# Attention for 16 rows of 8 heads: stacks and score maxima by quads of heads, one maximum in each of the 64 slots

## The edit

- The stacks of q and k are loaded by quads: heads 0 to 3 of a row at the middle of the row two before it, heads 4 to 7 at the start of the row before it. Each quad takes 12 transfers, half as large as before.
- The maxima of the next row stand one in each of the 64 slots, from slot 0 on. Their negated terms are made, stored and loaded in two parts: quad 0 at slot 34, quad 1 at slot 2 of the row that uses them (it is needed there at slot 32).
- The norm and the q and k work for the row after next move from slots 35 to 50 to slots 8 to 22.
- SyncE adds one to a semaphore of its own behind many of its waits.

```diff
@@ -405,16 +405,19 @@
         s_od = sem("out_copied_dve")
         s_ao = sem("norm_steps")
         s_poolstep = sem("pool_step")
+        s_spstep = sem("sync_step")
         block = ctx.enter_context(nc.Block())
 
         SLOTS = HEADS * TPB
         LAST = BATCH - 1
         MAXES = [("max", h, i) for h in range(HEADS) for i in range(TPB)]
         QK = [("turn",), ("q", 0), ("q", 1), ("q", 2), ("q", 3)]
-        LAG, END_MAXES = 7, 57
+        HQ = HEADS // QUAD
+        QUAD_SLOTS = SLOTS // HQ
+        QROWS = QUAD * TPB
         GROUPS = SLOTS // 2
-        NORM_SLOT = 35
-        QK_SLOTS = (37, 39, 40, 49, 50)
+        NORM_SLOT = 8
+        QK_SLOTS = (9, 11, 12, 21, 22)
 
         def place(slot):
 
@@ -426,6 +429,7 @@
             if b < LAST:
                 at[1][0].append(("v",))
             if b > 0:
+                at[2][0].append(("tops", 1))
                 for s, u in zip((4, 5, 6), (("out", 1), ("heads",), ("proj",))):
                     at[s][0].append(u)
             at[36][0].append(("out", 0))
@@ -433,26 +437,23 @@
                 for s, u in zip(QK_SLOTS, QK):
                     at[s][0].append(u)
             if b < LAST:
-                span = END_MAXES - LAG
-                for k in range(span):
-                    now = MAXES[k * len(MAXES) // span:(k + 1) * len(MAXES) // span]
-                    s = LAG + k
-                    at[s][1].extend(now)
-                at[END_MAXES][0].append(("tops",))
+                at[QUAD_SLOTS + 2][0].append(("tops", 0))
+                for s in range(SLOTS):
+                    at[s][1].append(MAXES[s])
             return at
 
         def row_of(use, b):
 
             if use in (("out", 1), ("heads",), ("proj",)):
                 return b - 1
-            if use[0] == "out":
+            if use[0] == "out" or use == ("tops", 1):
                 return b
             return b + (2 if use[0] in ("turn", "q") else 1)
 
         count = lambda plan: sum(len(before) + len(between) for before, between in plan)
         FULL = schedule(1)
 
-        START = [(use, 0) for use in QK + [("v",)]] + [(use, 1) for use in QK] + [(use, 0) for use in MAXES + [("tops",)]]
+        START = [(use, 0) for use in QK + [("v",)]] + [(use, 1) for use in QK] + [(use, 0) for use in MAXES + [("tops", 0), ("tops", 1)]]
 
         def use_base(b):
 
@@ -490,36 +491,82 @@
                 sp.wait_ge(s_split, r * 10 + (5 * n + 5))
                 sp.dma_start(part_rows[n], parts[n][:]).then_inc(s_pst, 16)
 
-            def load(r, n, dst):
-
-                sp.wait_ge(s_pst, r * 32 + (16 * n + 16))
-                for t, term in enumerate(TERMS):
-                    src = part_rows[n, :, term[n], :].rearrange("(h d) t -> d h t", d=HD)
-                    sp.dma_start(dst[t * HD:(t + 1) * HD, :, :], src).then_inc(s_stack, 16)
-
-            def stack(r, k, reused, more):
-                if reused:
-                    sp.wait_ge(s_score, (r - 1) * SLOTS)
-                load(r, 0, qs[k])
+            def go():
+                sp.sem_inc(s_spstep, 1)
+
+            def load(r, k, quad, first=False):
+
+                if not first:
+                    sp.wait_ge(s_stack, stacked(r, quad - 1))
+                    go()
+                heads = slice(quad * QUAD * HD, (quad + 1) * QUAD * HD)
+                for n, dst in enumerate((qs[k], ks[k])):
+                    for t, term in enumerate(TERMS):
+                        src = part_rows[n, heads, term[n], :].rearrange("(h d) t -> d h t", d=HD)
+                        sp.dma_start(dst[t * HD:(t + 1) * HD, quad * QUAD:(quad + 1) * QUAD, :], src).then_inc(s_stack, 16)
+
+            def maxima(r, k, quad, first=False):
+
+                rows = slice(quad * QROWS, (quad + 1) * QROWS)
+                sp.wait_ge(s_neg, (r * HQ + quad) * 4 + 4)
+                sp.dma_start(max_rows[:, quad * QROWS * P:(quad + 1) * QROWS * P].rearrange("j (u q) -> u j q", q=P),
+                             negp[rows]).then_inc(s_mst, 16)
+                sp.wait_ge(s_mst, (r * HQ + quad) * 16 + 16)
+                go()
+                if not first:
+                    sp.wait_ge(s_mld, (r * HQ + quad) * 16)
+                    go()
+                src = max_rows[:, quad * QROWS * P:(quad + 1) * QROWS * P].rearrange("j (h q) -> j h q", h=QUAD)
+                sp.dma_start(qs[k][KQ:KQ + 3, quad * QUAD:(quad + 1) * QUAD, :], src).then_inc(s_mld, 16)
+
+            def stacked(r, quad):
+                return r * 384 + 192 * (quad + 1)
+
+            def both(r):
+                store(r, 0)
+                sp.wait_ge(s_pst, r * 32 + 16)
+                go()
                 store(r, 1)
-                load(r, 1, ks[k])
-                sp.wait_ge(s_stack, r * 192 + 192)
+                sp.wait_ge(s_pst, r * 32 + 32)
+                go()
+
+            def row(b, k, more):
+
                 if more:
-                    store(r + 1, 0)
-
-                sp.wait_ge(s_neg, r * 4 + 4)
-                sp.dma_start(max_rows.rearrange("j (u q) -> u j q", q=P), negp[:]).then_inc(s_mst, 16)
-                sp.wait_ge(s_mst, r * 16 + 16)
-                sp.dma_start(qs[k][KQ:KQ + 3, :, :], max_rows.rearrange("j (h q) -> j h q", h=HEADS)).then_inc(s_mld, 16)
-
-            store(0, 0)
-            stack(0, 0, False, True)
-            stack(1, 1, False, True)
-            with sp.Fori(1, BATCH // 2 - 1) as i:
-                stack(i * 2, 0, True, True)
-                stack(i * 2 + 1, 1, True, True)
-            stack(LAST - 1, (LAST - 1) % 2, True, True)
-            stack(LAST, LAST % 2, True, False)
+                    sp.wait_ge(s_score, b * SLOTS)
+                    go()
+                    load(b + 1, 1 - k, 1)
+                maxima(b, k, 1)
+                if more == 2:
+                    sp.wait_ge(s_stack, stacked(b + 1, 1))
+                    go()
+                    both(b + 2)
+                    sp.wait_ge(s_score, b * SLOTS + QUAD_SLOTS)
+                    go()
+                    load(b + 2, k, 0)
+                if more:
+                    maxima(b + 1, 1 - k, 0)
+
+            both(0)
+            load(0, 0, 0, True)
+            load(0, 0, 1)
+            sp.wait_ge(s_stack, stacked(0, 1))
+            both(1)
+            load(1, 1, 0)
+            maxima(0, 0, 0, True)
+            load(1, 1, 1)
+            maxima(0, 0, 1)
+            sp.wait_ge(s_stack, stacked(1, 1))
+            both(2)
+            sp.wait_ge(s_score, QUAD_SLOTS)
+            load(2, 0, 0)
+            maxima(1, 1, 0)
+            with sp.Fori(0, (BATCH - 4) // 2) as i:
+                row(i * 2 + 1, 1, 2)
+                row(i * 2 + 2, 0, 2)
+            row(LAST - 2, (LAST - 2) % 2, 2)
+            row(LAST - 1, (LAST - 1) % 2, 1)
+            row(LAST, LAST % 2, 0)
 
         @block.gpsimd
         def _(pool):
@@ -594,7 +641,7 @@
                     if s == 1 and prev:
                         copy_out(b * 2 - 1, None, b * 10 + (20 if more else 10))
                     if s == SLOTS // 2 + 1:
-                        copy_out(b * 2, (base + outs[1]) * 2 + 2 if prev else None, None if prev else 20)
+                        copy_out(b * 2, (base + outs[1]) * 2 + 2 if prev else None, (b + 3) * 10 if more == 2 else BATCH * 10)
                     for use in plan[s][0] + plan[s][1]:
                         consume(u, use, 1 - k if use[0] == "v" else None)
                         u = u + 1
@@ -623,22 +670,22 @@
                 if kind in ("turn", "v", "heads"):
                     return
                 if kind == "tops":
+                    cols = slice(use[1] * QROWS, (use[1] + 1) * QROWS)
+                    no = r * HQ + use[1]
                     dve.wait_ge(s_free[0], u)
                     dve.wait_ge(s_free[1], u)
-                    nc.vector.tensor_tensor(top[:, 0:HEADS * TPB], tops[:, 0, :], tops[:, 1, :],
-                                            ALU.max).then_inc(s_top, 1)
-                    st = Steps(s_neg, r * 4)
+                    nc.vector.tensor_tensor(top[:, cols], tops[:, 0, cols], tops[:, 1, cols], ALU.max).then_inc(s_top, 1)
+                    st = Steps(s_neg, no * 4)
                     dve.wait_ge(s_ready, u * 2 + 2)
                     if reused:
-                        dve.wait_ge(s_mst, r * 16)
-                    nc.vector.tensor_scalar(neg[:], work[0:HEADS * TPB, 0:P], -1.0, None,
-                                            ALU.mult).then_inc(s_free[0], 1)
+                        dve.wait_ge(s_mst, (no - 1) * 16)
+                    nc.vector.tensor_scalar(neg[cols], work[cols, 0:P], -1.0, None, ALU.mult).then_inc(s_free[0], 1)
                     dve.wait_ge(s_free[0], u + 1)
                     dve.sem_inc(s_free[1], 1)
-                    st.link(dve, nc.vector.tensor_copy(negp[:, 0, :], neg[:]))
-                    st.link(dve, nc.vector.tensor_tensor(neg[:], neg[:], negp[:, 0, :], ALU.subtract))
```

(16 more changed lines are left out.)

## What the kernel has to compute

```python
B, N, C = (16, 1024, 128)        # the batch of this program; 8 heads of 16
q = _rope(q, n, HEAD_DIM)        # [b, 8, 1024, 16]
k = _rope(k, n, HEAD_DIM)
attn = jnp.einsum('bhqd,bhkd->bhqk', q, k) * SCALE
attn = jax.nn.softmax(attn, axis=-1)
out = jnp.einsum('bhqk,bhkd->bhqd', attn, v)
out = jnp.transpose(out, (0, 2, 1, 3)).reshape(b, n, c)
return out @ Wproj.T + bproj
```

## Baseline

| | us |
|---|---|
| median of 3 runs (lowest, highest) | 11511.12 (11504.69, 11531.71) |
| the profiled execution | 11522.43 |
| its span | 11520.7 |
| TensorE matmul busy | 8918.4 (77%) |
| VectorE busy | 5920.0 (51%) |
| ScalarE busy | 5434.3 (47%) |
| reductions of the maxima, L656 | 1278.1 (x2048, 683 ns each) |
| exp, L593 | 1037.0 (x1024, 1024 ns each) |

### One profiled run, no edit

One profiled execution on the slowest core, in us unless ns is written; L12 is line 12 of the kernel. 1 busy time (PEld: TensorE's weight loads), 2 busy tenths in 40 slices (PEclk: granted clock), 3 DMA queues, 4 the chain that ended last, 5 costly groups with the idle time before them and its releaser, 6 DMA issues. The chain is left out here.

```text
span 11520.7 us, 139139 instructions
## 1 busy us (share of the span) xinstructions
PE 8918.4 (77%) x45074; PEld 5500.9 (48%) x45281; DVE 5920.0 (51%) x8912; ACT 5434.3 (47%) x9698; POOL 3400.4 (30%) x2514
## 2 busy tenths in 40 slices
PE   5578888888899931677777777777777759999999
PEld 4412222222376620455555555555555546666666
DVE  2266666656322122677677777777777752222222
ACT  1124444444411210666666666666666653333333
POOL 7611100111133045344444444444444430000000
PEclk6579999989866975888888888888888889999999
DMA  2221122222000222000000000000000000000000
GB/s 87 58 36 28 26 34 32 34 34 34 10 18 14 70 66 62 1 4 4 5 4 5 4 5 4 5 4 5 4 5 1 4 22 8 9 7 9 7 9 8
DMA packets 211249, 227.32 MB, mean 20 GB/s; under 512 B 29193, under 2 KB 163505, under 8 KB 210248
## 3 DMA queue, kind: packets, MB, share of 16 engines
q1 hardware_dynamic: 182008, 169.50, 7.0%
q0 software_dynamic: 28672, 50.72, 1.5%
HBM read 139.32 MB, written 88.87 MB: 20 GB/s over the span
## 5 line engine op out<-in xcount | busy, mean ns | idle before, releaser
L1845 ACT ACTIVATE m_weighed<-m_stage,m_ct 128x256 f32<-128x256 f32 x3584 | 1420.9, 480 | 652.3 <-PE m_stage L2104 650.7
L593 ACT ACTIVATE a_pt<-a_score 128x1024 f32<-128x1024 f32 x1024 | 1037.0, 1024 | 1324.6 <-PE a_score L770 1321.3
L1998 DVE TENSOR_TENSOR_SCAN m_hb<-m_da,m_u 128x1024 f32<-128x1024 f32 x640 | 1463.2, 2286 | 362.7 <-ACT m_da L1863 230.2
L656 DVE TENSOR_REDUCE a_tops<-a_work 128x1 f32<-128x512 f32 x2048 | 1278.1, 683 | 430.3 <-PE a_work L743 415.0
L2104 PE MATMUL m_stage<-g_ident,m_hb 128*128 128x128 f32 x7168 | 1180.3, 301 | 205.5 <-ACT m_weighed L1845 149.0
L1974 DVE TENSOR_TENSOR m_u<-m_work,m_dtx 128x1024 f32<-128x1024 f32 x896 | 1102.5, 1231 | 380.0 <-PE m_work L2132 246.5
L2119 PE MATMUL m_y<-g_ident,m_weighed 128*128 128x128 f32 x7168 | 1161.1, 292 | 137.0 <-ACT m_weighed L1845 129.4
L1863 ACT ACTIVATE m_da<-m_dt,m_decay 128x511 f32<-128x511 f32 (+2 forms) x2048 | 1193.3, 673 | 28.2 <-POOL m_dtx L1691 28.2
L2119 PEld LDWEIGHTS m_y<-g_ident,m_weighed 128*128 128x128 f32 x7168 | 910.6, 151 | 487.0 <-ACT m_weighed L1845 231.9
L2104 PEld LDWEIGHTS m_stage<-g_ident,m_hb 128*128 128x128 f32 x7168 | 927.3, 155 | 434.8 <-ACT m_weighed L1845 295.4
L2374 DVE SCALAR_TENSOR_TENSOR t_h<-t_down,t_comb,t_h 128x128 f32<-128x128 f32 x1024 | 288.2, 344 | 1572.3 <-PE t_down L2430 1572.3
(11 more groups left out here) (291 smaller groups left out, 11969.2 us busy)
## 6 DMA issues: line engine op xcount, KB each, us to landing
part_rows<-a_parts SPq DMA_DIRECT2D x32, 768.0 KB, 4.4
a_qs<-part_rows SPq DMA_DIRECT2D x96, 256.0 KB, 8.7
a_ks<-part_rows SPq DMA_DIRECT2D x96, 256.0 KB, 8.3
slots_x<-e_zeros SPq DMA_DIRECT2D x20, 512.0 KB, 4.8
x_rows<-slots_x SPq DMA_DIRECT2D x16, 640.0 KB
slots_y<-x_outs SPq DMA_DIRECT2D x16, 640.0 KB, 4.5
first_layer_out<-g_h SPq DMA_DIRECT2D x16, 512.0 KB, 3.3
m_hl<-first_layer_out SPq DMA_DIRECT2D x16, 512.0 KB, 4.0
```

The costliest lines, as they stand in the source:

```text
L593: nc.scalar.activation(pt[:, s % RING, :], score[s % 2][:], ACT.Exp, scale=HD ** -0.5).then_inc(s_exp, 1)
L656: ins = nc.vector.tensor_reduce(tops[:, c, col:col + 1], work[:, cols], AX_X, ALU.max)
L1845: ins = nc.scalar.activation(weighed[:, i, cut], stage[bank][:, cut], ACT.Copy, scale=ct[s][:, (t0 + t) // P, q:q + 1])
L1998: ins = nc.vector.tensor_tensor_scan(hb[:, r, d, :], da[:, r, d, :], ups[:], 0.0, ALU.mult, ALU.add)
```

## Timing with the edit

The kernel now needs 0.83% less time.

The changed kernel takes 11415.58 us (median of 4 runs, 11402.42 to 11419.26) against 11507.91 us (4 runs, 11504.29 to 11531.71). The ratio is 0.9917, 95% interval 0.9904 to 0.993: 92 us less, where 166 were forecast. The time lies inside the stated range, at its slow end.

What follows compares the result with a forecast made beforehand. One chain of phases bounds the kernel, VectorE and TensorE pacing attention's middle in turn. Rows 11.7 us shorter, 15 times, save 175 us, less some 10 at the beginning: 11345 us, range 11265 to 11430; faster 0.93.

Steps and rivals of the forecast that it cites:

- the even spacing: Attention's middle stretch: 32 pairs of slots at 3.31 us, 105.9 us, replace 11 at 3.31 and 14 at 4.50, 99.4 us.
- Two waits go: TensorE's waits in attention for the ks stack (4.52 us) and maximum rows (0.98 us, 2.37 a row earlier) disappear.
- A row of 141.2 us after 152.9: One row of attention shortens from 152.9 to 141.2 us, 11.7 us less in each of 15 rows.
- three stretches: One attention row before the change, split into start 29.8 us, middle 114.9 us and end 7.4 us.
- the second set of maxima: In an attention row, maxima made in two parts add about 1.5 us; TensorE waits 1.31 us for one set.
- Other work carried over unchanged, 33.8 us a row: Attention work besides paired and bare slots stays: 15.5 us in the middle and 18.3 us in the start.
- A half clock behind the projection may cost more: In attention, TensorE's reduced clock after the projection might cost more; no size is given in the text.
- Some 10 us lost at the beginning: Before attention, the k stack's loads no longer begin before both parts are stored and split, costing some 10 us.
- What attention saves moves the end by as much: The whole span is one chain of phases, so attention's saving or loss moves the kernel's end equally.
- The other side: Work-buffer handovers in the first 23 slots idle both engines, 13 us per row more, ending at 11530 us; slower 0.03.

## Looking back

### Why the prediction was right in direction and nearly twice too large

The main cause of the 92 us is that TensorE waits less in attention. Before, it waited 71.7 us for the stack of the next row (its q and k terms, loaded from device memory) and 33.5 us for the maximum rows (the negated maxima, loaded likewise); after, 0 and 3.4 us. Its waits for the reductions of the maxima fell from 90.9 to 11.9 us, as these now stand one in a slot. With the loads by quads kept and the maxima put back in 50 slots, 14 of which had two, the kernel took 11470.76 us: 43 us less than the kernel before took beside it (11513.8), and 55 us more than the changed one. Its last exp, the end of attention, started at 2960.9 us, against 3056.2 before and 2922.5 after. So the quads (with the q and k work moved ahead) bring 95.3 of the 133.7 us by which attention ended earlier, and the even spacing 38.4; by the medians the spacing brings the larger part. Both count; which counts more is not shown.

- **Two waits go.** Right that they go, and in their sum by luck. They were put at 4.52 and 1.0 to 2.4 us a row, some 83 to 104 us over 15 rows; 101.8 us of waiting went. But TensorE had waited for the stack in ten rows only, 2.7 to 17.8 us each. In the five rows that begin with the jump back of the row loop it waited for nothing that the profile shows, 9.4 to 12.1 us each.
- **A row of 141.2 us after 152.9.** Nearly right for rows without a jump of the loop: they take 142.5 us. The term was mis-sized for the five rows that begin with the jump, 152.3 us. The prediction did not look at the loop: the wait there was 56.2 us in all before and 35.6 after. With the load for heads 4 to 7 begun eight slots later 17.1 us of that stayed and the last exp started 27.2 us earlier. With the load in its place and no maxima in the first seven slots of a row 20.3 us stayed. So the load adds to the wait, but not alone. The Trainium skill ("Runtime: NRT & Kernel Launch", Instruction fetch mechanics) says that a taken branch whose target is not among the instructions held forces a fetch by DMA before the engine goes on. The trace agrees as far as it goes: with the load moved away the DMA queues hold only four instruction packets around the turn, and TensorE waits 3.30 us there. The sum also has a small slip: its three stretches make 152.1 us, not 152.9, so 0.8 us a row, 12 us over 15 rows, was counted as gain without a source.
- **The even spacing.** This term was mis-sized. The price of a pair of slots with two maxima, 3.31 us, stood again in the trace after, and the wait for the second set of maxima was about the 1.5 us put down for it (48.2 us in 31 times). But against 4.50 us for a pair with three and about 1 us for a slot without, the sum gave 7.5 us a row, and 6 after the second set of maxima, where putting the maxima back in 50 slots cost 2.6 by the last exp and 3.7 by the medians. A likely reason, argued and not tried: a slot without maxima leaves the work buffer (the one PSUM buffer that all this work passes through) to the value, output and projection work, which a price per slot leaves out.
- **Other work carried over unchanged, 33.8 us a row.** This step failed. The norm of the tokens, from which q and k are made, moved along to a slot directly ahead of the transposes that read it. TensorE waited for it 14 times, 40.7 us, where it had waited 24.3 us behind the norm before. With the norm behind slot 5 in place of 8 the wait was gone, the last exp started at 2873.7 us and the kernel took 11381.26 us, 34 us less than the changed one.
- **A half clock behind the projection may cost more.** It did not, on the whole: over attention the granted clock was 0.92 before and 0.93 after, and the matmuls took 2035.9 and 2031.2 us.
- **Some 10 us lost at the beginning.** Wrong, and small: the first exp starts at 683.9 us after 685.2. It is the q stack whose loads had begun before both parts were stored, at 550.5 us (565.7 after); the k stack's, which end the loading, start at 567.3 and 568.4 us.
- **What attention saves moves the end by as much.** This step failed too. The last exp came 133.7 us earlier in the profile and the end 105.0. Mamba took 4953.4 and 4930.0 us in two profiles of the kernel before, and 4985.2, 4979.3 and 4978.5 us in three with the changed attention: 39 us more in the mean. The same 18417 matmuls took 3495.6 and 3469.6 us there before and 3514.7 to 3520.7 us after, at a granted clock of 0.86 and 0.85, which is nearly all of it. A pause of 115.3 us more ahead of Mamba changed it by 0.8 us, so its start does not seem to be the cause; why the clock is lower is open.
- **The other side**, that handovers of the one work buffer in the first 23 slots would cost 13 us a row more, did not come. TensorE's waits for a reduction ahead of the q work and the transposes came to 16.6 us after 11.1, 0.4 us a row more.

Together: attention was forecast 165 us shorter (175 less 10) and the profile shows 133.7; the norm's 40.7 us alone would fill that gap. Of what attention gained, 32 us came back in Mamba against the first profile of the kernel before (105.0 us left) and 55 us against the second (149.1 us gained, 93.7 left); the medians differ by 92. That the time fell inside the range is in part luck: the range was wide enough for two losses that the prediction had not looked for.

### What to carry to other kernels

When work is moved to earlier slots, move its producers by more than its consumers: directly ahead of its reader, 2.13 us of norm made TensorE wait 2.9 us a row, and three slots earlier nothing. Keep a burst of transfers away from the jump of a loop, since instructions come by the same engines: here that took 18.5 of 35.6 us of waiting away. And in a chain of phases, measure how long each later phase takes as well: one that shares no line with the change gave back 32 of 134 us here, or 55 of 149 against the second profile. Profiles and medians can also divide a gain differently, as they did between the quads and the even spacing; look at both before naming the larger part.

### What the runs showed of the hardware that was not expected

- A turn of the row loop costs TensorE 3.4 us with no transfers beside it (17.1 us in 5 turns), 7.1 us with a stack load beside it (35.6 us in 5), and 4.1 us with the load beside it and no maxima in the first seven slots (20.3 us in 5).
- One phase with unchanged code took 4930.0 to 5005.9 us in eight profiles of this program and its variants, where the last phase took 2055 us in every profile (before: 11520.7 - 9465.6 = 2055.1; after: 11415.7 - 9360.6 = 2055.1). A difference of 30 us in a total of 11400 is therefore no proof of anything in the edited phase; its own end in the trace tells more, though it too moved by up to 15.4 us between profiles of one kernel.
- Behind an idle wait of 2.91 us bf16 matmuls took 0.63 in place of 0.39 us, at a granted clock of 0.61 and then 0.54, so a wait of TensorE can cost more than its length: removing 40.7 us of waiting moved the end of attention by 48.8 us against one profile and by 36.5 us against another.
